# Four projections in a row, then four large products, on TensorE from batch 16 on

**Trace summary.** How to read it: one execution, slowest core, us unless ns; L and a number is a source line. 1 busy time by engine, 2 the same in 40 slices (tenths; PEclk the granted TensorE clock), 3 DMA queues, 4 the chain that set the end, 5 groups by cost and what they waited for, 6 DMA issues and landing times.

```text
span 1184.8 us, 20961 instructions
## 1 busy us (share of the span) xinstructions
PE 1176.8 (99%) x6246; PEld 1006.8 (85%) x6247; DVE 943.0 (80%) x929; ACT 884.8 (75%) x1794; POOL 614.0 (52%) x1180
## 2 busy tenths in 40 slices
PE   8999999999999999999999999999999999999998
PEld 6888888888888888888888888888888888888887
DVE  6888778887888788778878887888788778877887
ACT  7777777777777777777777777777777777777773
POOL 2365555555455555555554555555545545554554
PEclk9999999999999999999999999999999999999999
DMA  7453433344443444433444434433333333333311
GB/s 267 131 174 107 145 121 112 118 149 135 124 128 132 129 124 133 151 110 120 141 142 124 124 127 139 124 106 134 114 106 114 133 107 106 121 127 106 107 71 72
DMA packets 43510, 149.77 MB, mean 126 GB/s; under 512 B 5722, under 2 KB 7131, under 8 KB 43484
## 3 DMA queue, kind: packets, MB, share of 16 engines
q1 hardware_dynamic: 40136, 141.12, 34.5%
q0 software_dynamic: 2304, 8.39, 4.5%
q10 hardware_dynamic: 1044, 0.01, 0.1%
HBM read 74.00 MB, written 75.50 MB: 126 GB/s over the span
## 4 chain that ended last, share of the span: by engine, by line
PE 98%; ACT 1%; DVE 0%; issue 0%; POOL 0%; DMA 0%; DVEq 0%; POOLq 0%
PE big_ps L405 77%; PE h_ps L364 19%; PE big_ps L417 0%; PE big_ps L444 0%; DVE h L509 0%; ACT xc L286 0%; ACT hw L309 0%; ACT x_copy L278 0%; POOL hw L741 0%; DVE signT L550 0%; PE idle_ps L417 0%; ACT w_sign L319 0%; DMA ys<-in_fside_8xS 0%; PE big_ps L431 0%; ACT hi L294 0%
## 5 line engine op out<-in xcount | busy, mean ns | idle before, releaser
L405 PE MATMUL big_ps<-signT,hi 128*128 128x512 f32 x2032 | 639.8, 395 | 1.3 <-DVE signT L550 0.8
L405 PE MATMUL big_ps<-signT,lo 128*128 128x512 f32 x2032 | 628.8, 390 | 0.0
L309 ACT ACTIVATE hw<-h,lnw_t 128x128 f32<-128x128 f32 x1016 | 311.7, 389 | 267.1 <-DVE h L509 267.1
L769 POOL TENSOR_TENSOR rstd_side<-var_side,neg_half 32x4 f32<-32x4 f32 x128 | 275.3, 2151 | 399.7 <-DVE var_side L545 399.7
L405 PEld LDWEIGHTS big_ps<-signT,lo 128*128 128x128 f32 x2032 | 381.5, 188 | 81.2
L405 PEld LDWEIGHTS big_ps<-signT,hi 128*128 128x128 f32 x2032 | 372.4, 188 | 73.5 <-issue 1.8
L509 DVE TENSOR_TENSOR h<-h_ps,bias_dev 128x1024 f32<-128x1024 f32 x128 | 156.7, 1224 | 224.2 <-PE h_ps L364 224.2
L364 PEld LDWEIGHTS h_ps<-subj_w,xc 128*128 128x128 f32 x2048 | 249.7, 193 | 11.8 <-issue 2.3
L364 PE MATMUL h_ps<-subj_w,xc 128*128 x2048 | 251.1, 276 | 1.0 <-ACT xc L286 1.0
L775 POOL COPY rstd<-rstd_side 32x1 f32<-32x1 f32 x512 | 198.9, 388 | 23.8
L759 POOL COPY sq_side<-sq_turn 32x32 f32<-32x32 f32 x512 | 120.9, 236 | 128.9 <-DVE sq_turn L535 113.2
(11 more groups left out here) (61 smaller groups left out, 336.8 us busy)
## 6 DMA issues: line engine op xcount, KB each, us to landing
out<-ys SPq DMA_DIRECT2D x127, 512.0 KB, 2.9
first_xs<-in_x SPq DMA_DIRECT2D x64, 512.0 KB, 4.0
w_rows<-in_x SPq DMA_DIRECT2D x64, 512.0 KB, 4.0
out<-out_shift POOLq DMA_DIRECT2D x16, 512.0 KB, 5.3
w_rows<-in_L_ffn_weight SPq DMA_DIRECT2D x8, 512.0 KB, 9.5
subj_w<-in_L_cond_weights SPq DMA_DIRECT2D x1, 512.0 KB, 4.9
out_gain<-in_L_ffn_gamma SPq DMA_DIRECT2D x1, 512.0 KB, 13.1
w_rows<-in_L_ffn_ln_bias SPq DMA_DIRECT2D x1, 512.0 KB, 6.7
```

What stands on the lines that cost most here:

```text
L309: last = nc.scalar.activation(hw[:, par, k * P:(k + 1) * P], h[:, par, k * P:(k + 1) * P], ACT.Copy, scale=lnw_t[:, k:k + 1])
L405: return nc.tensor.matmul(big_ps[:, par, o:o + HALF], part[:, par, k * P:(k + 1) * P], signT[:, k, o:o + HALF], start=(k == 0 and part is hi),
L769: nc.gpsimd.tensor_tensor(rstd_side[:], var_side[:], neg_half[0:Q, :].broadcast_to([Q, NQ]), ALU.pow).then_inc(rstd_side_done, 1)
```

**Old kernel.**

| what | value |
|---|---|
| median of 3 runs | 1186.76 us (1186.05 to 1186.96) |
| the profiled execution: time, span | 1186.67 us, 1184.8 us |
| PE (matmul) busy | 1176.8 us, 99% |
| PEld (weight load) busy | 1006.8 us, 85% |
| DVE (VectorE) busy | 943.0 us, 80% |
| ACT (ScalarE) busy | 884.8 us, 75% |
| POOL (GpSimd) busy | 614.0 us, 52% |
| mean granted TensorE clock | 1.0 of full speed |
| chain that ended last | PE 98%, ACT 1% |

**Computes.**

```python
w = weights[subjects]; b = bias[subjects]              # (128,128,128), (128,128)
h = jnp.einsum('bct,bcd->bdt', x, w) + b[:, :, None]   # projection
mean = jnp.mean(h, axis=-1, keepdims=True)
var = jnp.mean(jnp.square(h - mean), axis=-1, keepdims=True)
xn = (h - mean) * jax.lax.rsqrt(var + EPS) * ln_weight + ln_bias
out = jnp.einsum('bsk,ok->bso', xn, jnp.sign(weight))  # large product
out = out * jnp.max(jnp.abs(weight)) * gamma + beta
x = x + out
```

**Modification.** From batch 16 on, TensorE does the projections of batches n+1 to n+4 in a row, alternating between two PSUM tiles, and then the large products of batches n to n+3. The second PSUM tile is the joined room of `idle_ps` and `spare_ps`. `xc` and `h` get four slots each; the two new ones of each lie in `w_sign`, which is no longer read by then. ScalarE and VectorE get orders for groups of four. A projection waits until the `h` of two batches before has been taken.

```diff
+        xcs = (xc[:, 0, :], xc[:, 1, :], in_signs(0), in_signs(1))
+        hs = (h[:, 0, :], h[:, 1, :], in_signs(2), in_signs(3))
...
+        other_ps = ps("other_ps", [P, T])
+        h_pss = (h_ps[:], other_ps[:])
...
# ScalarE
-                if steady:
+                if slot is not None:
+                    act.wait_ge(projected, b - (GROUP - 1))
+                elif steady:
                     act.wait_ge(projected, b - 1)
...
+            def group(n, u, loads, size, more):
+                def ahead(j):
+                    centre(n + GROUP + j, u + GROUP + j, loads + (u + GROUP + j) // UNROLL, True, j % GROUP)
+                weigh(n + 1, 1, 1, True)
+                high_part(n + 1, 1, True)
+                square(n + 1, 1)
+                weigh(n + 2, 0, 2, True)
+                if more > 0:
+                    ahead(1)
+                square(n + 2, 2)
+                high_part(n + 2, 0, True)
+                weigh(n + 3, 1, 3, True)
+                if more > 1:
+                    ahead(2)
+                square(n + 3, 3)
+                high_part(n + 3, 1, True)
+                if size == GROUP:
+                    weigh(n + 4, 0, 0, True)
+                if more > 2:
+                    ahead(3)
+                if size == GROUP:
+                    square(n + 4, 0)
+                    high_part(n + 4, 0, True)
+                if more > 3:
+                    ahead(4)
# TensorE
-                if not first:
+                if alternate:
+                    pe.wait_ge(h_done, b - 1)
+                elif waits:
                     pe.wait_ge(h_done, b)
...
-            for i in range(1, PE_UNROLL):
-                window(i, i, i >= 2)
-            with pe.Fori(1, B // PE_UNROLL - 1) as g:
-                for u in range(PE_UNROLL):
-                    window(PE_UNROLL * g + u, u, True)
...
+            for i in range(1, LATE):
+                project(i + 1, slot_of(i + 1))
+                large_product(i, i % 2, i >= 2)
+            def group(n):
+                for j in range(1, GROUP + 1):
+                    project(n + j, j % GROUP, to=j % 2, alternate=True)
+                for j in range(GROUP):
+                    large_product(n + j, j % 2, True)
+            with pe.Fori(LATE // GROUP, B // GROUP - 1) as g:
+                group(GROUP * g)
...
# VectorE
-                if steady:
+                if slot is not None:
+                    dve.wait_ge(squared, b - (GROUP - 1))
+                    dve.wait_ge(hw_done, b - (GROUP - 1))
+                elif steady:
...
+            def group_window(m, u, stores, taken, late, ahead):
+                scale_product(m, u)
+                for j in range(1, taken + 1):
+                    take_h(m + 1 + j, u + 1 + j, True, (u + 1 + j) % GROUP, alternate=True)
+                add_x(m, u, stores, late)
+                if ahead:
+                    low_part(m + 2, u % 2, True)
+                    sum_partitions(m + 2)
+                    shift_x(m + 2, u + 2)
+                    variance(m + 2)
...
             with dve.Fori(LATE // UNROLL, B // UNROLL - 1) as g:
-                for u in range(1, UNROLL + 1):
-                    window(UNROLL * g + u, u, (UNROLL // 2) * g + (u - 1) // 2, True, shift_x)
+                for u in range(-1, UNROLL - 1):
+                    group_window(UNROLL * g + u, u, (UNROLL // 2) * g + u // 2,
+                                 GROUP if u % GROUP == GROUP - 1 else 0, True, True)
```

More of the change, by code:

```diff
@@ L46 @@
 UNROLL = 8
-PE_UNROLL = 4
+GROUP = 4
+SPREAD = 14
 FIRST_SLOTS = 4
@@ L113, in adaln_ffn, with in_signs, slot_of @@
         bias_row = ys[0:1, 0, :]
+        def in_signs(n):
+            return w_sign[:, 2 * n:2 * n + 2, :].rearrange("p k o -> p (k o)").bitcast(f32)
+        xcs = (xc[:, 0, :], xc[:, 1, :], in_signs(0), in_signs(1))
+        hs = (h[:, 0, :], h[:, 1, :], in_signs(2), in_signs(3))
+        def slot_of(b):
+            return b % 2 if b < SPREAD else b % GROUP
         def xs(u):
@@ L126, in adaln_ffn @@
         idle_in = sb("idle_in", [P, HALF], bf16)
-        idle_ps = ps("idle_ps", [P, HALF])
-        spare_ps = ps("spare_ps", [P, HALF])
+        other_ps = ps("other_ps", [P, T])
+        idle_ps = other_ps[:, 0:HALF]
+        spare_ps = other_ps[:, HALF:T]
+        h_pss = (h_ps[:], other_ps[:])
         def last_ps(o, width):
@@ L134, in adaln_ffn @@
         turn_ps = [tile.bitcast(bf16).rearrange("p (k o) -> p k o", k=K)
-                   for tile in (big_ps[:, 1, 0:HALF], big_ps[:, 1, HALF:T], big_ps[:, 0, HALF:T], spare_ps[:])]
+                   for tile in (big_ps[:, 1, 0:HALF], big_ps[:, 1, HALF:T], big_ps[:, 0, HALF:T], spare_ps)]
         x_loaded = [sem(f"x_loaded{n}") for n in range(UNROLL)]
@@ L272, in _, with centre @@
                .then_inc(lnw_loaded, 16)
-            def centre(b, u, loads, steady):
+            def centre(b, u, loads, steady, slot=None):
                 par = u % 2
@@ L283, in centre @@
                 act.wait_ge(mean_done, b + 1)
-                if steady:
+                if slot is not None:
+                    act.wait_ge(projected, b - (GROUP - 1))
+                elif steady:
                     act.wait_ge(projected, b - 1)
-                nc.scalar.activation(xc[:, par, :], xs(u), ACT.Identity,
+                nc.scalar.activation(xcs[par if slot is None else slot], xs(u), ACT.Identity,
                                      bias=x_mean_neg[:, par:par + 1]).then_inc(centred, 1)
@@ L294, in high_part, with square, weigh @@
                 nc.scalar.activation(hi[:, par, :], hw[:, par, :], ACT.Copy).then_inc(hi_done, 1)
-            def square(b, par, first=False):
+            def square(b, slot, first=False):
                 if not first:
                     act.wait_ge(sq_turned, b)
-                nc.scalar.activation(sq[:], h[:, par, :], ACT.Square, scale=1.0 / math.sqrt(T))\
+                nc.scalar.activation(sq[:], hs[slot], ACT.Square, scale=1.0 / math.sqrt(T))\
                   .then_inc(squared, 1)
-            def scale_and_square(b, par, steady, squares=True):
+            def weigh(b, par, slot, steady):
                 act.wait_ge(h_done, b + 1)
@@ L309, in scale_and_square @@
                     last = nc.scalar.activation(hw[:, par, k * P:(k + 1) * P],
-                                                h[:, par, k * P:(k + 1) * P],
+                                                hs[slot][:, k * P:(k + 1) * P],
                                                 ACT.Copy, scale=lnw_t[:, k:k + 1])
                 last.then_inc(hw_done, 1)
+            def scale_and_square(b, par, steady, slot=None, squares=True):
+                slot = par if slot is None else slot
+                weigh(b, par, slot, steady)
                 high_part(b, par, steady)
                 if squares:
-                    square(b, par)
+                    square(b, slot)
             def sign(j):
@@ L341, in _ @@
             square(2, 0)
-            for i in range(2, UNROLL):
+            for i in range(2, SPREAD - 2):
                 window(i, i, 1, True)
[L344 to L352, removed]
+            act.wait_ge(lnb_step, K)
@@ new lines, in _ @@
+            for i in range(SPREAD - 2, LATE - 1):
+                ahead = 2 * i - (SPREAD - 4)
+                centre(ahead, ahead, ahead // UNROLL + 1, True, slot_of(ahead))
+                scale_and_square(i + 1, (i + 1) % 2, True, slot_of(i + 1))
+                centre(ahead + 1, ahead + 1, (ahead + 1) // UNROLL + 1, True, slot_of(ahead + 1))
+            scale_and_square(LATE, 0, True, 0)
+            centre(LATE + GROUP, LATE + GROUP, (LATE + GROUP) // UNROLL + 1, True, 0)
+            def group(n, u, loads, size, more):
[23 more added lines that the diff above has]
+                    ahead(4)
@@ L355, in _, with project @@
+            with act.Fori(LATE // UNROLL, B // UNROLL - 1) as g:
+                for u in (0, GROUP):
+                    group(UNROLL * g + u, u, g + 1, GROUP, GROUP)
+            group(B - 2 * GROUP, 0, B // UNROLL, GROUP, GROUP - 1)
+            group(B - GROUP, GROUP, B // UNROLL, GROUP - 1, 0)
         @block.tensor
         def _(pe):
-            def project(b, par, first=False):
+            def project(b, slot, waits=True, to=0, alternate=False):
                 s = pe.value_load(subj_id[0:1, bass.ds(b, 1)], min_val=0, max_val=S - 1)
@@ L360, in project @@
                 pe.wait_ge(centred, b + 1)
-                if not first:
+                if alternate:
+                    pe.wait_ge(h_done, b - 1)
+                elif waits:
                     pe.wait_ge(h_done, b)
                 for k in range(K):
-                    last = nc.tensor.matmul(h_ps[:, k * P:(k + 1) * P], xc[:, par, k * P:(k + 1) * P],
+                    last = nc.tensor.matmul(h_pss[to][:, k * P:(k + 1) * P], xcs[slot][:, k * P:(k + 1) * P],
```

(49 more changed lines are left out.)

**After the run.** Run time stayed within half a per cent, up by 0.35%.

| kernel | median | lowest to highest | runs |
|---|---|---|---|
| before | 1186.47 us | 1186.05 to 1186.96 | 6 |
| after | 1190.9 us | 1190.35 to 1191.18 | 6 |

The ratio is 1.0035, with a 95% interval of 1.0025 to 1.0045. The profiled execution of the changed kernel has a span of 1188.4 us, against 1184.8 us.

The account below looks back on a forecast made before the run. TensorE was taken to bound the kernel throughout. From 1186.8 us, 8.0 saved on turns and 4.8 added by waits gave 1183.6, or 1179 if partly hidden; forecast 1183.3 us, 1178.5 to 1190 in 8 of 10 cases.

Parts of the forecast that it names:

- TensorE bounds the kernel throughout, only what shortens its stream counts: TensorE, whole kernel: on 98% of the chain with no idle between batches, so only shortening its stream saves time.
- A turn from projection to large product costs 0.095 us, 84 turns give 8.0 us: TensorE's switch from projection to large product: about 0.095 us each; grouping by four removes 84, saving 8.0 us.
- The third projection waits 0.17 us per group for the first taking, 4.8 us: TensorE, each group's third projection: waits some 0.17 us until VectorE has taken the first `h`; 28 groups add 4.8 us.
- The fourth then comes just in time: TensorE, each group's fourth projection: after the third's wait it comes just in time, with no added cost counted.
- ScalarE and VectorE have 20 to 25% slack, so no wait there: ScalarE and VectorE: work per batch unchanged, 20 to 25% slack, inputs for next products early enough; no wait expected.
- The other side: Between projections: late takings or subject loads, waits 0.4 us or more per group; at 0.5, 1192.8 us; slower given 0.14.

**Why the prediction was wrong.**

I forecast 1183.3 us; it became 1190.9 us, slower by 0.35%, outside the range of 1178.5 to 1190.

**The main cause.** Four projections in a row run on two PSUM tiles, so the third has to wait until VectorE has taken the first `h`, and the fourth until it has taken the second. These waits cost 6.8 us in all (5.4 ahead of third projections, 1.4 ahead of fourth ones, over 27 groups); the third projection's weight load came 0.24 us behind the end of the first taking in every one of them. The turns between the two kinds of product that the grouping saves were worth 3 us at most. The difference, 3.8 us, is most of the 4.4 us that the kernel lost. It was shown from both sides. With groups of two, where no projection has to wait for its PSUM tile, the kernel took 1185.1 us, 1.6 us less than the kernel before. With groups of four, but only half of each `h` taken (so the wait ends 0.53 us earlier) and GpSimd's late DMA adds issued two batches later, no gap was left but in the first group, and it took 1185.0 us, 2.1 us less than the kernel before in the same comparison (1187.05).

**"TensorE bounds the kernel throughout, only what shortens its stream counts": right.** In the changed kernel and the six tried after it the change in the gaps of the weight-load stream gives the change in time within 1 us, mostly within 0.4.

**"A turn from projection to large product costs 0.095 us, 84 turns give 8.0 us": wrong, the larger error.** It is about 0.035 us (a batch takes 9.073 us in the kernel before, and 16 x 0.1115 + 32 x 0.2267 us are 9.038), and 84 of them give 3.0 us. I took the shown start of the first large matmul as the end of the projection, 1.70 us after its start, and the long pair behind it as the price of a turn. But the projection's 16 matmuls start 0.1115 us apart, which the same rows hold: 1.95 us from first start to last end, less one duration of 0.275 us, is 15 steps of 0.112. So a projection is 1.784 us long and the large product began 0.08 us later than shown; most of the "turn" was the projection itself, which no order of work saves. "Perfetto Trace Analysis" of the Trainium skill (Per-engine timelines) says that TensorE's end times are computed from the instruction's size and a delay of SBUF and are not observed. This trace agrees for the ends: nearly every matmul of a projection is shown with 0.275 us, though the next starts 0.112 us behind it. Here a matmul's start was not to be trusted either; the starts of weight loads, in a full stream, gave the true lengths.

**"The third projection waits 0.17 us per group for the first taking, 4.8 us": right in kind, too small in sum.** The bare wait was 0.105 us, and that it came near is luck, for both of its sides were wrong. Counted from the first matmul of the group, I had the third projection's weight load due at 3.17 us, and it was due at 3.46, since a projection is longer than I read and its weight load starts 0.12 us before its first matmul, not 0.23, when another projection precedes it. I had `h` free at 3.35 us (2.10 + 1.22 are 3.32) and counted nothing from there to the weight load, which took 0.24 us, so it could start at 3.56. That the 4.8 us lie near the 5.4 measured ahead of third projections is luck as well, since the bare wait gives 2.9 of them. Three things came on top that I had not counted:
- In every second group the first taking started 0.16 us later and the third projection waited 0.26 us. Moving VectorE's variance, which had given VectorE a wait for GpSimd of 108.9 us in all, out of the way brought its slack back (it waited 130.6 us for large products in place of 4.8) and left this alternation as it was. What remains, by the records and not by a run, is VectorE's own issue chain behind its wait, 0.27 against 0.11 us.
- In the first group VectorE came late behind GpSimd and the third projection waited 0.95 us; with the variance moved, 0.26 us.
- "The fourth then comes just in time" held only in groups without a DMA issue at their head. With one, the load of the subject number for VectorE's second taking took 1.1 to 1.3 us in place of 0.3, the taking came late and the fourth was 0.05 to 0.24 us late. TensorE's long load, for the third projection, cost nothing here; it came to light only when the takings were cut in half (0.14 to 0.18 us). With the DMA adds two batches later that was gone and the kernel took 1189.6 us, 1.3 us less.

**"ScalarE and VectorE have 20 to 25% slack, so no wait there": wrong for VectorE.** Its work per batch fits in 9.07 us with room, but a group leaves it waiting among the takings, so its other work has to fit into the 7.25 us of each large product, and it waited for GpSimd besides. Putting just its 1.3 us of scaling behind the takings made the kernel take 1200.0 us.

**The other side.** I had named longer waits between the projections as the way to a slower kernel, with late takings and late subject loads as their reasons, at 0.4 us or more per group against 8 us gained. Late takings happened, at 0.25 us per group in all; TensorE's late loads were hidden behind them. That was enough, because the gain was 3 us and not 8; with the right turn, the break-even would have been 0.11 us per group, below the wait that I had forecast myself.

**What stays open.** Why the alternation exists was read from records and not tried. Nor was a complete kernel with groups of four and both late takings and slow loads removed: its nearest run leaves half of the takings out. The terms as measured, 1186.5 - 3.0 + 6.8, give 1190.3 us; 0.6 us of the 1190.9 are in no gap that was counted. Why a load of a subject number is slow beside a DMA issue is not known.

**What to carry to other kernels.**

Before paying for a new order on the bounding engine, measure the turn it saves as (time per batch) less (number of matmuls x their steady spacing), not from the two rows at the seam: here the seam showed 0.095 us and the balance left 0.035. When work is put in a row, look at the consumer of each item as well: with two homes, item three starts only after item one was produced, noticed and carried off. Here the taking began 2.32 us behind the group's first weight load, took 1.22 us, and 0.24 us later the third projection's weight load started: 3.79 us (rounded), where the two projections ahead of it were through at 3.68. With groups of two nothing waited. And slack counted over a whole period says nothing once the work is bunched; count it for each stretch.

**What I had not expected of the hardware.**

- A register load of a number from on-chip memory took 0.3 us, but 0.93 to 1.3 us in groups at whose head GpSimd issued a DMA of 512 KB, on TensorE's queue and VectorE's alike (up to 1.45 us with VectorE's variance moved). In the kernel before, with the same DMAs, TensorE's longest was 0.50 us. With the DMAs two batches later, it was 0.54 us. VectorE's own loads took 0.55 us in the median in the kernel before, in stretches with DMAs and without, so a DMA issue is not all that slows them: `L504 DVEq TENSOR_LOAD <-subj_id x128: 300/546/592` (minimum, median and maximum in ns).
- VectorE started 0.11 us after its wait for a projection ended, or 0.27 us where register operations and more semaphore tests stood behind that wait.
- TensorE's next weight load started 0.24 us after the taking that freed its PSUM tile had ended (taking at 2.32 us for 1.22 us, load at 3.79 us, rounded, counted from the group's first weight load).
- Projections on different weights, different PSUM tiles and different subject numbers follow one another at exactly the inner spacing (1.784 us) when nothing is waited for: the number itself, loaded in time, is free.
